# Low halves of the attention on GpSimd, output products one step later, two value products inside the steps, and a new order at the end

## What was changed

GpSimd makes the low halves of Wq, Wo, the attention output and the router's input during the attention loop. The output products of a pair t stand one step later, and so do the routing steps of the first two tiles. Two of the four value products of the last 512 positions move from ahead of the loop to steps 0 and 1, with a store of their own; the parts of the queries of t = 1 move from steps 0 to 2 to steps 2, 4, 5, 7 and 8. The keys of the last positions are stored before their values. Behind the loop the last attention output and the router's input of the last tile are turned by TensorE (transpose, copy, subtraction) and not by DMA, the output products 62 and 63 are made in two pieces around the last weighting, and the last two tiles share one choice of the top 8.

```diff
...
-        Q_AT = {3: (0, 0), 4: (0, 1), 7: (1, 0), 8: (1, 1), 9: (2, 0), 10: (2, 1)}
-        Q_END = {4: 0, 8: 1, 10: 2}
-        WO_AT = {1: 4, 2: 5, 5: 6, 6: 7, 11: 0, 12: 1, 13: 2, 14: 3}
+        Q_AT = {4: (0, 0), 5: (0, 1), 8: (1, 0), 9: (1, 1), 10: (2, 0), 11: (2, 1)}
+        Q_AT_FIRST = {2: (0, None), 4: (1, 0), 5: (1, 1), 7: (2, 0), 8: (2, 1)}
+        V_AT = {0: 2, 1: 3}
+        WO_AT = {2: 4, 3: 5, 6: 6, 7: 7, 12: 0, 13: 1, 14: 2, 15: 3}
         WO_AT_LAST = {1: 4, 2: 5, 5: 6, 6: 7, 9: 0, 10: 1, 13: 2, 14: 3}
-        WO_SPLIT, WQ_SPLIT = {6: 0, 7: 1, 8: 2, 9: 3}, {12: 0, 13: 1, 14: 2, 15: 3}
-        WQ_LOAD, WO_LOAD = {5: 0, 6: 1, 7: 2, 8: 3}, {3: 0, 4: 1, 5: 2, 6: 3}
+        WO_SPLIT, WQ_SPLIT = {7: 0, 8: 1, 9: 2, 10: 3}, {12: 0, 13: 1, 14: 2, 15: 3}
+        WQ_LOAD, WO_LOAD = {8: 0, 9: 1, 10: 2, 11: 3}, {3: 0, 4: 1, 5: 2, 6: 3}
...
+        def q_at(m):
+            t, u = m // UPS, m % UPS
+            return (Q_AT_FIRST if t == 0 else Q_AT if t < TS - 1 else {}).get(u)
+
...
+            project_v(4, TPB - 1, latent(TPB - 1))
+
...
+            def value_product(at, tt):
+                pe.wait_ge(v_lo_ok, 5 * 4 + tt - 1 if tt < 2 else 5 * 4 + tt)
+                for c in range(NC):
+                    ins = passes(bank(at, KVD), split_passes(lambda h: latent(TPB + tt)(c, h), lambda h: wv[:, h, c, :]),
+                                 c == 0, c == NC - 1)
+                ins.then_inc(v_ready, 1)
+
+            value_product(3, 0)
...
-            project_v(5, 2, latent(TPB + 2))
-            project_v(5, 3, latent(TPB + 3))
+            value_product(4, 1)
...
                 t, u = m // UPS, m % UPS
                 if m == 1:
-                    pe.wait_ge(v_lo_ok, 6 * 4)
+                    pe.wait_ge(v_lo_ok, 5 * 4 + 2)
...
-                if t == 0 and u < NJ:
+                if m in V_AT:
                     side_free(m)
-                    q_product(7, 1, u, None)
-                elif 0 < t < TS - 1 and u in Q_AT:
-                    j, part = Q_AT[u]
-                    if part == 0:
+                    value_product(7, V_AT[m])
+                elif q_at(m) is not None:
+                    j, part = q_at(m)
+                    if part != 1:
                         pe.wait_ge(w_split, wq_n((t + 1) // 2) + RING)
                         side_free(m)
                     q_product(7, (t + 1) % B, j, part)
...
+            def turn_last(js):
+                for j in js:
+                    ins = nc.tensor.transpose(bank(4)[:, j * P:(j + 1) * P], o_tok[:, 1, j * P:(j + 1) * P], ident[:, :])
...
+            def out_last(at, half, js):
+                for j in js:
+                    ins = passes(bank(at), split_passes(lambda h: o_t[:, 1, h, j, :],
+                                                        lambda h: wo[:, h, j, half * 512:(half + 1) * 512]),
+                                 j == 0, j == NJ - 1)
+                if j == NJ - 1:
...
             weigh(NU - 3)
             pe.wait_ge(fin_ok, 5)
             expert_mix(7, 2, 1)
             weigh(NU - 2)
             pe.wait_ge(exp_ok, NU)
+            expert_mix(5, 3, 0)
+            pe.wait_ge(o_ok, NU - 1)
+            turn_last((0, 1))
             out_product(0, 60)
             out_product(1, 61)
+            pe.wait_ge(fin_ok, 7)
+            expert_turn(5, 4)
+            pe.wait_ge(lt_lo, 1)
+            out_last(2, 0, (0, 1))
+            out_last(3, 1, (0, 1))
             weigh(NU - 1)
-            expert_turn(4, 4)
             pe.wait_ge(fin_ok, 6)
-            expert_mix(7, 3, 0)
-            expert_mix(2, 3, 1)
+            expert_mix(7, 3, 1)
+            pe.wait_ge(o_ok, NU)
+            turn_last((2,))
+            pe.wait_ge(lt_lo, 2)
+            out_last(2, 0, (2,))
+            out_last(3, 1, (2,))
+            pe.wait_ge(wx_ok, 5)
             router(5, 5)
-            pe.wait_ge(fin_ok, 7)
+            pe.wait_ge(fin_ok, 8)
             expert_mix(7, 4, 0)
-            pe.wait_ge(fin_ok, 8)
-            expert_mix(2, 4, 1)
-            pe.wait_ge(wo_free, 61)
-            out_product(0, 62)
-            pe.wait_ge(wo_free, 62)
-            out_product(1, 63)
-            pe.wait_ge(wx_ok, 5)
+            expert_mix(6, 4, 1)
             expert_turn(4, 5)
+            for half in range(2):
+                pe.wait_ge(wo_free, 61 + half)
+                pe.wait_ge(y7_ok, half + 1)
+                for c in range(half * NC // 2, (half + 1) * NC // 2):
+                    ins = nc.tensor.transpose(bank(half)[:, c % 4 * P:(c % 4 + 1) * P],
+                                              y4_buf[:, 1, c * P:(c + 1) * P], ident[:, :])
+                ins.then_inc(t7_ready, 1)
             pe.wait_ge(fin_ok, 9)
             expert_mix(7, 5, 0)
             pe.wait_ge(fin_ok, 10)
-            expert_mix(2, 5, 1)
+            expert_mix(6, 5, 1)
             pe.wait_ge(lg_taken, 6)
             router(5, 6)
+            pe.wait_ge(wo_free, 63)
+            pe.wait_ge(t7_lo, 2)
+            router_last(2, 7)
             pe.wait_ge(wx_ok, 6)
             expert_turn(4, 6)
-            pe.wait_ge(lg_taken, 7)
-            router(5, 7)
+            pe.wait_ge(wo_free, 64)
+            expert_turn(3, 7)
             pe.wait_ge(fin_ok, 11)
             expert_mix(7, 6, 0)
             pe.wait_ge(fin_ok, 12)
-            expert_mix(2, 6, 1)
-            pe.wait_ge(wx_ok, 7)
-            expert_turn(4, 7)
-            pe.wait_ge(fin_ok, 13)
-            expert_mix(7, 7, 0)
-            pe.wait_ge(fin_ok, 14)
-            expert_mix(2, 7, 1)
+            expert_mix(6, 6, 1)
+            expert_mix(0, 7, 0)
+            expert_mix(1, 7, 1)
...
             take_logits(5, 5)
             expert_exp(5)
-            expert_norm(7)
+            act.wait_ge(ln_ok, LN4 + 8)
+            act.wait_ge(y4_lo, 6)
+            for half in range(2):
+                hs = slice(half * 512, (half + 1) * 512)
+                affine(y4_buf[:, 1, hs], x_tile(7, half * 512, 512), cols(rstd, LN4 + 7, 1), cols(nmr, LN4 + 7, 1)
+                       ).then_inc(y7_ok, 1)
+            for half in range(2):
+                act.wait_ge(t7_ready, half + 1)
+                copy(slab(7, HI)[:, half * 512:(half + 1) * 512], bank(half)).then_inc(t7_hi, 1)
             expert_weights(4, 5)
             expert_scale(5)
             take_logits(5, 6)
             expert_exp(6)
...
             dve.wait_ge(w_hi, W_E + 1)
             minus(rw[:, :, NE:2 * NE], stage[:, 0, 0:NC * NE].rearrange("p (c n) -> p c n", c=NC), rw[:, :, 0:NE]
                   ).then_inc(w_split, 1)
@@ -1415,21 +1494,14 @@
                 row_max(m)
                 if m >= LAG:
                     invert(m - LAG)
-                if o_at(m) is not None:
-                    take_low_o(o_at(m))
-                if t % 2 == 0 and u - 1 in WO_SPLIT:
...
-                if m > 0 and tp % 2 == 0 and up in WQ_SPLIT and tp < TS - 2:
-                    s = WQ_SPLIT[up]
-                    split_wq(wq_n(tp // 2 + 1) + s, s)
-                if last in LOW4:
-                    expert_low(LOW4[last])
                 if last in ROUTE:
                     logits(ROUTE[last])
                 if last in CHOOSE:
-                    choose(CHOOSE[last])
...
+            def take_low_last(js):
+                dve.wait_ge(lt_hi, 1 + js.start // 2)
+                minus(o_t[:, 1, LO, js, :], bank(4)[:, js.start * P:js.stop * P].rearrange("p (j q) -> p j q", q=P),
+                      o_t[:, 1, HI, js, :]).then_inc(lt_lo, 1)
...
             invert(NU - 3)
-            choose(4)
             take_out(NU - 3)
             add_mix(7, 2, 1)
-            expert_low(5)
             invert(NU - 2)
             take_out(NU - 2)
+            add_mix(5, 3, 0)
+            take_low_last(slice(0, 2))
+            choose(4, 4)
             add_out(0, 60)
             add_out(1, 61)
             expert_stats(6)
             invert(NU - 1)
             take_out(NU - 1)
-            take_low_o(NU // G - 1)
-            add_mix(7, 3, 0)
-            add_mix(2, 3, 1)
-            expert_low(6)
+            take_low_last(slice(2, 3))
+            add_mix(7, 3, 1)
+            add_out(2, 62)
+            add_out(3, 63)
+            expert_stats(7)
             logits(5)
+            choose(5, 5)
             add_mix(7, 4, 0)
-            add_mix(2, 4, 1)
-            choose(5)
-            add_out(0, 62)
-            add_out(1, 63)
-            expert_stats(7)
-            expert_low(7)
+            add_mix(6, 4, 1)
+            for half in range(2):
+                hs = slice(half * 512, (half + 1) * 512)
+                dve.wait_ge(t7_hi, half + 1)
+                minus(slab(7, LO)[:, hs], bank(half), slab(7, HI)[:, hs]).then_inc(t7_lo, 1)
+            add_mix(7, 5, 0)
+            add_mix(6, 5, 1)
             logits(6)
...
+            def take_low_o(k):
+                pool.wait_ge(o_hi_ok, k + 1)
```

(155 more changed lines are left out.)

56 lines of the change are left out of this document (24 added, 32 removed).

## What the kernel has to compute

```python
# x (2, 512, 1024), ctx (2, 1024, 1024), float32
x = x + tanh(g0) * (fake_quant(layernorm(x)) @ fake_quant(ctx))
x = x + tanh(g1) * low_rank_ffn(layernorm(x))
# layer 1: grouped attention, 16 heads, 4 key/value heads of 96
hidden = concat([ctx, layernorm(x)], axis=1)        # 1536 positions
q = layernorm(x) @ Wq.T ; k = hidden @ Wk.T ; v = hidden @ Wv.T
x = x + tanh(g2) * (softmax(q @ k.T / sqrt(96)) @ v) @ Wo.T
# top-8 router over 64 experts that only hold a bias
s = softmax(layernorm(x) @ router_weight.T + router_bias)
w, i = top_k(s, 8)
x = x + tanh(g3) * (layernorm(x) * sum(w) + sum(w * expert_bias[i]))
```

## Where the time went without the edit

| | before |
|---|---|
| time, median of 3 runs | 1147.8 us (1147.14 to 1150.96) |
| the profiled execution: time / span | 1143.45 us / 1141.6 us |
| TensorE busy | 1064.7 us (93%) |
| VectorE / ScalarE / GpSimd busy | 704.6 (62%) / 627.3 (55%) / 518.3 us (45%) |
| chain that ended last | TensorE 75%, VectorE 7%, ScalarE 4%, DMA 4% |

### One profiled run, no edit

How to read it: one execution, slowest core, us unless ns; L and a number is a source line. 1 busy time by engine, 2 the same in 40 slices (tenths; PEclk the granted TensorE clock), 3 DMA queues, 4 the chain that set the end, 5 groups by cost and what they waited for, 6 DMA issues and landing times.

```text
span 1141.6 us, 18647 instructions
## 1 busy us (share of the span) xinstructions
PE 1064.7 (93%) x7304; PEld 592.3 (52%) x7304; DVE 704.6 (62%) x1165; ACT 627.3 (55%) x697; POOL 518.3 (45%) x237
## 2 busy tenths in 40 slices
PE   6999999999999979999999999999899999988973
PEld 2555534444554545555555555555555555655541
DVE  7673828654222478655666755667755656788774
ACT  4674723532121666655666655666665657677732
POOL 4314436443000455555654555555555655555520
PEclk9999999999999989999999999999999999999986
DMA  9752572852232999999999999999999998999972
GB/s 349 239 193 75 200 264 92 162 103 50 65 97 83 221 192 186 182 205 194 190 170 198 165 210 191 178 181 210 164 205 201 171 204 163 159 178 180 189 166 92
DMA packets 516038, 197.37 MB, mean 173 GB/s; under 512 B 482123, under 2 KB 496587, under 8 KB 515955
## 3 DMA queue, kind: packets, MB, share of 16 engines
q1 hardware_dynamic: 515954, 196.24, 82.0%
HBM read 56.72 MB, written 13.63 MB: 62 GB/s over the span
## 4 chain that ended last, share of the span: by engine, by line
PE 75%; DVE 7%; ACT 4%; DMA 4%; SPq 3%; POOL 3%; issue 3%; DVEq 0%; POOLq 0%; ACTq 0%
PE ps L497 34%; PE ps L691 15%; PE ps L665 10%; PE ps L706 8%; PE ps L708 4%; DVE p_max L1330 3%; POOL region_y L1483 3%; DMA region_q<-region_q 2%; ACT region_b L1073 2%; SPq L466 1%; PE ps L600 1%; PE ps L573 1%; SPq L443 1%; DVE bn L1119 1%; DMA region_o<-region_y 1%
## 5 line engine op out<-in xcount | busy, mean ns | idle before, releaser
L1483 POOL TENSOR_TENSOR region_y<-p,region_b 128x1536 f16<-128x1536 f32 x128 | 396.7, 3099 | 399.0 <-ACT region_b L1073 349.6
L1067 ACT ACTIVATE p<-ps,p_max 128x1536 f32<-128x1536 f32 x128 | 197.3, 1541 | 229.8 <-DVE p_max L1330 229.7
L1330 DVE TENSOR_REDUCE p_max<-ps 128x1 f32<-128x1536 f32 x128 | 224.7, 1756 | 113.3 <-PE ps L691 113.3
L691 PE MATMUL ps<-region_q,region_c 96*128 96x512 f16 x1152 | 271.8, 381 | 0.0
L706 PE MATMUL ps<-region_q,region_c 128*128 128x192 f16 x1536 | 210.6, 248 | 20.9 <-DVE region_c L1346 11.8
L1073 ACT ACTIVATE region_b<-ps,p_max 128x1536 f16<-128x1536 f32 x128 | 196.5, 1535 | 25.9 <-DMA region_c<-region_b 25.8
L708 PE MATMUL ps<-region_q,region_o 128*128 128x96 f16 x1536 | 205.3, 207 | 0.0
L706 PEld LDWEIGHTS ps<-region_q,region_c 128*128 128x128 f16 x1536 | 151.4, 99 | 43.3 <-DVE region_c L1346 16.7
L691 PEld LDWEIGHTS ps<-region_q,region_c 96*128 96x128 f16 x1152 | 106.2, 98 | 108.8 <-issue 2.6
L708 PEld LDWEIGHTS ps<-region_q,region_o 128*128 128x128 f16 x1536 | 151.4, 99 | 12.2 <-issue 0.2
L497 PE MATMUL ps<-region_w,region_q 128*128 128x512 f16 x576 | 140.9, 392 | 13.2 <-DMA region_q<-region_q 11.5
(11 more groups left out here) (111 smaller groups left out, 1062.3 us busy)
## 6 DMA issues: line engine op xcount, KB each, us to landing
stage<-ctx_t_in SPq DMA_DIRECT2D x16, 512.0 KB, 5.6
stage<-ctx_in SPq DMA_DIRECT2D x16, 512.0 KB, 4.5
stage<-wq_in SPq DMA_DIRECT2D x16, 384.0 KB, 4.0
stage<-wo_in SPq DMA_DIRECT2D x16, 384.0 KB, 4.4
k_scratch<-region_o SPq DMA_DIRECT2D x12, 384.0 KB, 5.7
v_scratch<-region_o SPq DMA_DIRECT2D x6, 768.0 KB, 6.0
region_q<-k_scratch SPq DMA_DIRECT2D x8, 576.0 KB, 5.7
region_q<-v_scratch SPq DMA_DIRECT2D x8, 576.0 KB, 6.2
```

The source lines that it names most:

```text
L691: ins = nc.tensor.matmul(bank(NSB * (m % 2) + sb_), q_head[0:HD, b, h, hq, qt * P:(qt + 1) * P], k_head[0:HD, b, hk, sb_ * 512:(sb_ + 1) * ...
L1067: nc.scalar.activation(p32[:, m % 2, :], rows, ACT.Exp, bias=p_max[:, m % 4:m % 4 + 1], accum_out=den[:, m % 4:m % 4 + 1]).then_inc(e32_ok, 1)
L1330: nc.vector.reduce_max(p_max[:, m % 4:m % 4 + 1], rows, axis=AX, negate=True).then_inc(max_ok, 1)
L1483: return nc.gpsimd.tensor_tensor(out, a, b, op)
```

## Forecast, written ahead of the run

The prediction took TensorE to bound the attention loop, idling only where in-order waits end late. Its terms 5 + 8 - 1 + 3 - 2 + 11 = 24 us gave 1124 us; allowing for new waits, it forecast 1126 us, range 1117 to 1138 us.

## Measured

Run time went down by 2.6%.

The changed kernel takes 1118.6 us, the median of 4 runs (1116.8 to 1120.1), against 1148.5 us before: a ratio of 0.974, 95% interval 0.971 to 0.976, so 29.9 us less. The profiled execution of after took 1116.84 us with a span of 1115.0 us, 26.6 us shorter than the span before; it was the fastest of its four, and the profiled execution of before (1143.45 us) was faster than every timed one of that kernel.

The account below looks back on a forecast made before the run.

Parts of the forecast that it names:

- VectorE relieved: Attention loop: subtractions of 1.50 and 1.31 us leave VectorE ahead of its take-out; 5 of 11.8 us TensorE wait come back.
- Output products a step later: Attention loop: transposes get one step more before the output product; 8 of 11.5 us TensorE wait come back.
- GpSimd has room: Attention loop: GpSimd fits the added low halves in steps of some 5.5 us; p_lo a little later, 1 us charged.
- The rival: Attention loop: GpSimd's added work delays p_lo, holding TensorE 1 us in half of 128 steps; about 1188 us, chance of slower 0.05.
- First steps: Loop start: starting two value products earlier and spreading query parts returns 3 us, less about 2 us for loading first queries.
- the feared wait for the first queries: Loop start: less work covers the loading of the first queries, costing about 2 us.
- The end: From 1100 us, last tile's chain: output products wait less, last router input needs no DMA, one choice fewer; 11 us gained.

## Afterwards

### Why the prediction was right, and where its steps were wrong

The kernel was forecast at 1126 us (1117 to 1138) and took 1118.6 us against 1148.5 us before. The direction held and the time lies near the lower end of the range, but the number was partly luck: terms that were too large stood in for the largest real one, which was not in the sum. The main cause of the gain is that four loads of a weight moved in SyncE's queue behind the instructions that free their buffers; that edit alone gave 14.6 of the 29.9 us.

**What was missed: the loads of Wq.** They moved from steps 5 to 8 to steps 8 to 11 of an even pair, and the prediction didn't price that. This is the largest single cause of the measured gain. In the kernel before, SyncE came to such a load up to two steps before its buffer was free, and stood there (584.0 to 588.3 us in t = 2) while the transposes of p queued behind it; 30 us later an output product started 2.5 us late, and TensorE's clock then fell for some microseconds. With this one line changed in the kernel before, that product started 0.4 us late and the kernel took 1135.4 instead of 1150.0 us; with the loads put one step ahead of the freeing instructions again, the changed kernel took 1130.0 instead of 1118.6 us (9.5 us more by the ratios). So the line is worth 10 to 15 us of the 30.

**VectorE relieved, counted as 5 us: wrong.** The prediction took the 11.8 us that TensorE waited for VectorE's take-out as time to be had back. The wait did fall, to 1.5 us, but with the low halves back on VectorE the changed kernel took 1119.3 us, 0.8 us more, and the wait was 4.2 us: the other edits shorten it without this one. With the low halves moved alone the kernel before took 1152.2 us, 2 us more. When one wait went, another stood behind it: in that kernel the take-out's wait fell from 11.8 to 4.5 us, but that for the turned output grew from 11.5 to 18.0 us and that for p_lo's transposes from 6.1 to 8.9 us.

**Output products a step later, counted as 8 us: right in size.** With all side products of the pairs after the first, and the weight pieces, one step later, the kernel before took 7.5 us less, with the wait for the turned output gone and 4 us more of waiting for p_lo's transposes. The pair t = 6, which has no Wq load, shows this unmixed: 91.9 us before and with the late loads alone, 88.7 us with the later steps alone.

**GpSimd has room, charged with 1 us: right in the durations, too low in the wait.** A weight piece took 1.65 us and an output 0.92 us against estimates of 1.6 and 0.8 us; p_lo stayed at 3.10 us. But TensorE waited 10.4 us for p_lo's transposes in the changed kernel, and 4.2 us with the low halves back on VectorE: 6 us more on GpSimd, against 2.7 us less for the take-out. As the two kernels differ by 0.8 us only, these waits don't turn into time one to one. The rival, p_lo late by 1 us in half of the steps and 1188 us, did not come about.

**First steps, counted as 3 - 2 = 1 us: undersized.** With the value products ahead of the loop the changed kernel took 1122.0 us, 3.4 us more; as the intervals touch, the size is uncertain. TensorE had idle time in the first pair for both products, and the feared wait for the first queries was 0.8 us in the trace. The window that the prediction read as the first steps, 400 to 420 us, holds the row maxima of steps 6 to 9. In steps 2 to 5 TensorE was hardly idle:

```profile
380.00:400.00 20.00, 19.83 (x143) 11.18 (x142) 10.53 (x15) 13.13 (x13) 11.09 (x4) 1.00 1.00 200
```

**The end, counted as 11 us: oversized.** From the row maximum of step 127 to the end it is 57.5 us before and 50.1 us after, 7.4 us; in all kernels measured here with the old end it was 57.5 to 58.4 us, with the new one 48.1 to 50.1 us. Which of its parts pays was not tested. What the prediction left out is the last pair, t = 7, up to step 127: the routing of the first two tiles a step later stands in it, and it went from 86.0 to 90.2 us, with more waits of TensorE in front of the routing's transposes (4.8 to 7.1 us) and a lower mean clock (0.97 to 0.94). Kernels with the old routing also showed 87.6 to 91.0 us here, so its cause stays open; without a run of its own the routing is not shown to be it.

Together the pieces leave a fair account: 10 to 15 us for the loads, about 7 us for the later steps, 3 us for the values, 7 us at the end and 4 us lost in the last pair make 23 to 28 us of the 29.9; the single parts don't add up exactly, since some come from medians and some from one trace each.

### What to carry to other kernels

A transfer whose buffer comes free late must stand in its queue behind the instruction that frees it, or all that is queued after it inherits the wait: look for holes in the queue's own timeline that end with a load, even if the engines show no wait there. A wait of the bounding engine is worth only what lies between it and the next-latest input; before counting it, ask when the other inputs land. And read a diff's tables of step numbers as closely as its code: the largest effect here was four step numbers in one line.

### What the runs showed of the hardware

- One hold of 4.3 us in SyncE's queue (584.0 to 588.3 us before) was still felt by a product at 621.8 us: it started 2.51 us late, and 0.41 us late with only the four loads moved. A transpose of 128x1536 float16 kept the queue for 1.4 to 2.8 us, waits of about 1 us for p_lo included, and there are two in each step of about 5.4 us, beside the loads.
- How long a subtraction of two operands from SBUF takes on VectorE depends on GpSimd. Of the 28 of 128x768 in the kernel before, the 9 during which GpSimd did nothing took 0.94 or 0.95 us; the others took 1.06 to 3.46 us, and what is left after subtracting the time that GpSimd worked beside them is about 0.8 us each. The first of these two ran while GpSimd was idle (587.0 to 589.3 us), the second while GpSimd made p_lo until 605.4 us:

```profile
587.34 0.94 DVE L1112 TENSOR_TENSOR region_w<-stage,region_w 128x768 f16<-128x768 f32 x1
...
604.21 2.02 DVE L1112 TENSOR_TENSOR region_w<-stage,region_w 128x768 f16<-128x768 f32 x1
```

  The mean of 1.50 us that the prediction gives for a weight piece is thus in good part time in which the subtraction hardly got on beside GpSimd. GpSimd's own p_lo stayed at 3.10 us. By the Trainium skill (GPSIMD Engine Reference, "1. Specifications") the two engines share SBUF interfaces, with contention for VectorE instructions that have two SBUF inputs; the durations agree with it.
- After pauses of 2.51 and 2.63 us of TensorE in the pairs t = 2 and 4 before, the granted clock was 0.70 (622 to 626 us) and 0.71 (803 to 807 us); the pairs t = 1 to 6 of the changed kernel ran at 1.00 throughout.
